# Attention layers of a graph network: the last two batches in another order, and the first table's small operations for groups of blocks

## The chip, the core and the metric

The kernel runs on one core of a Trainium2 chip. The metric is the device time of one execution in microseconds (us). Engines are called as in the profile: PE (matrix products and transposes), DVE, ACT, POOL, and SP, which only issues transfers; PEld is PE's weight load.

## What is computed

A graph network over 6250 nodes with 256 features and 100000 edges, sorted by destination, in four layers: a relational sum, a mean-neighbour layer with batch norm, three attention layers with four heads of 64 features, and a degree-normalised sum. Each is added to its input and normalised. The change touches the attention layers:

```
feat = (h @ W).reshape(N, H, D)
el = jnp.sum(feat * al[None], axis=-1)
er = jnp.sum(feat * ar[None], axis=-1)
e = jax.nn.leaky_relu(el[src] + er[dst], NEG_SLOPE)
m = jax.ops.segment_max(e, dst, num_segments=N)
ex = jnp.exp(e - m[dst])
den = jax.ops.segment_sum(ex, dst, num_segments=N)
a = ex / jnp.maximum(den[dst], 1e-9)
out = jax.ops.segment_sum(a[:, :, None] * feat[src], dst, num_segments=N)
```

## The kernel before

Nodes lie in 49 blocks of 128, edges in tiles of 128. A step is one tile against one block that it reaches: 830 steps, in 52 batches of 16 (numbered 0 to 51; the last has 14). Before the attention layers, `first_gat_table` makes the first table: a row of 260 values per node, for each head 64 features and one logit part `el`; the four values `er` of a node go to the tile `er_all`. Per block, DVE applies the batch norm (L1188, L1192, L1196), takes statistics (L1201, L1208), and makes the reciprocal deviation (L1214) and an offset (L1216) from a root by ACT (L1228). ACT then normalises the block (L1233), PE transposes it (L1259, L1260), ACT copies that (L1240), PE multiplies it by the weights (L1267), ACT copies the product out in three operations (L1247 to L1249), and SP stores it. Engines run in their own written order; semaphores hold them apart.

The attention layers a2, a3 and a4 are calls of `aggregate_gat`. POOL gathers a tile's 128 source rows for each step (L657), and does nothing else until its last gather. For each batch there is a chain that gives the weights: `el` is taken from the gathered rows (`logit_parts`, L1820), transposed (`turn`, L2019), scanned for running maxima within rows (`within_rows`, L1838 and L1839), over the rows' ends (`across_rows`, L1846 to L1856), and once more (`tops`, L1864 and L1867), with small transposes on PE between (`turn_ends`, `turn_carries`, `turn_tops`). A table of ones and zeros `hot_t` (of edges against nodes, transposed) times `er_all` gives `er` per edge (`er_of_edges`, four groups of four products, L2048, each after a load of block numbers into registers). DVE adds it up (`edge_sums`, L1872, and `logits`, L1877 to L1892), and ACT takes the exponential `ex` (L1992). Then the rows are multiplied by it, by ACT (L2007) and in the last two batches for ten of 16 steps by POOL (`weigh`, L1714). PE sums each step with a second one-hot table `hot` (L2084), and DVE adds the product to the block's row sums (`accumulate`, L1916). When a block goes on from one batch to the next, its sums are rescaled (`rescale`, L1903 and L1907) by a factor that PE spreads (`factor`, L2065) from DVE's `growth` (L1898).

The order is written out by hand: in batch k the steps' sums are interleaved with the chain of batch k + 1. `hot_t` is made by DVE (`edge_hots`, L1812), for batch 51 by POOL (L1728); `hot` is made by DVE in halves of eight steps (`one_hots`, L1803), for the second half of batch 50 and the first of batch 51 by POOL, one step at a time (L1722). Beside the sums, finished blocks are turned into the next layer's table (`next_attention`, `BesideLast`; the copies out are L1401 to L1403).

POOL's work behind its last gather, before:

```
pool.wait_ge(er_done, k)
nc.gpsimd.tensor_scalar(hot_t[:], dst_t[:, k % 2, :], iota_p[:], None, ALU.is_equal).then_inc(last_hott, 1)
weigh(KG - 2)
one_hots(KG - 2, 1)
one_hots(KG - 1, 0)
weigh(KG - 1)
```

## Time and profile before

| what | value |
|---|---|
| median of 3 runs | 6648.32 us (6646.89 to 6649.51) |
| profiled execution | 6665.68 us, its span 6663.9 us |
| mean granted clock of PE | 0.797 of full speed |
| busy share of the span: PE, DVE, ACT, POOL | 72%, 67%, 43%, 69% |
| first attention table | about 2332 to 2434 us |
| attention layers' gathers, first to last | 2434.7 to 3468.7, 3512.4 to 4549.3, 4595.3 to 5630.1 us |
| first gather of the layer behind the third attention | 5689.5 us |

Times in the rows are in us from the span's start, durations too; "idle before" is how long the engine had done nothing, with what ended that. The profiled execution carries 1.8 us around its span and is 17.4 us longer than the median of the timed runs.

### The profile page before, as it was taken

How to read it: one execution, taken by the hardware profiler on the slowest of the kernel's cores; microseconds unless marked ns; L12 is line 12 of the kernel's file. 1: busy time of each engine (PE TensorE's matmuls, PEld its weight loads, DVE VectorE, ACT ScalarE, POOL GpSimd, SP SyncE). 2: the span in 40 equal slices, each digit the busy share in tenths (PEclk: the TensorE clock that was granted, in tenths of full speed). 3: DMA queues.
4: the chain of work that ended last, by engine and by line, in shares of the span. 5: the costliest groups of instructions: out<-in, count | busy, mean ns of one | idle time of the engine just before them, and what ended most of it. 6: DMA issues, size and time to landing. Idle time of an engine off the chain costs nothing. (4 is left out here: it accounts for less than half of the span.)

```text
span 6663.9 us, 112652 instructions
## 1 busy us (share of the span) xinstructions
PE 4786.8 (72%) x16858; PEld 2829.6 (42%) x16858; DVE 4476.4 (67%) x11774; ACT 2887.4 (43%) x11591; POOL 4630.8 (69%) x4887
## 2 busy tenths in 40 slices
PE   9977777768777757777775777775776776676666
PEld 4444554544443434444443444443444444333333
DVE  5145656555555578888886888886888888555555
ACT  3310000000000067888875888885788887000000
POOL 0057777767777727777776777777777777677776
PEclk9988888777777777888786887887788778777777
DMA  6444444433333345555544555554555554344343
GB/s 205 157 138 123 121 122 121 120 106 108 108 108 108 102 142 142 143 141 145 140 117 134 142 141 145 141 140 147 139 141 141 145 140 113 103 114 115 114 115 105
DMA packets 440236, 865.44 MB, mean 130 GB/s; under 512 B 117294, under 2 KB 266183, under 8 KB 439531
## 3 DMA queue, kind: packets, MB, share of 16 engines
q0 software_dynamic: 228592, 629.90, 34.5%
q1 hardware_dynamic: 172032, 190.97, 9.0%
q10 hardware_dynamic: 38906, 37.37, 1.8%
q14 instruction: 532, 4.35, 0.2%
q8 instruction: 174, 2.85, 0.2%
HBM read 755.73 MB, written 102.10 MB: 129 GB/s over the span
## 5 line engine op out<-in xcount | busy, mean ns | idle before, releaser
L657 POOL DMA_INDIRECT rows_a<-table,rows_src x2454 | 2358.1, 961 | 884.4 <-issue 527.3
L834 PE MATMUL ps<-rows_a,hot_a 128*128 x4980 | 1905.8, 502 | 749.9 <-DMA rows_a<-table,rows_tile_a 345.6
L2007 ACT ACTIVATE rows_a<-rows_a,ex_a 128x64 f32<-128x64 f32 x9588 | 2321.2, 337 | 0.0
L2084 PE MATMUL ps<-rows_a,hot_a 128*128 128x260 f32 x4908 | 1821.2, 491 | 158.9 <-DVE agg L1916 145.2
L774 DVE TENSOR_TENSOR agg<-agg,ps 128x256 f32 (+1 forms) x2490 | 1045.7, 420 | 1232.7 <-PE ps L834 1173.8
L718 POOL DMA_INDIRECT rows_a<-table,rows_tile_a x1468 | 1395.2, 950 | 448.2 <-issue 226.6
L834 PEld LDWEIGHTS ps<-rows_a,hot_a 128*128 128x128 f32 x4980 | 1034.1, 238 | 1543.0 <-DVE agg L774 784.6
L1916 DVE TENSOR_TENSOR agg<-agg,ps 128x260 f32 x2490 | 1038.9, 417 | 319.9 <-PE ps L2084 133.6
L2084 PEld LDWEIGHTS ps<-rows_a,hot_a 128*128 128x128 f32 x4908 | 977.9, 231 | 448.9 <-issue 343.3
L718 POOL DMA_INDIRECT rows_a<-table,row x765 | 728.0, 952 | 233.5 <-issue 140.2
L2174 ACT ACTIVATE root_a<-mv_a,eps 128x1 f32<-128x1 f32 x49 | 14.4, 295 | 955.8 <-DVE mv_a L2197 955.8
L2019 PE MATMUL ps<-ident,el_a 128*64 128x128 f32 x156 | 57.8, 370 | 516.1 <-DVE fac_a L1903 503.5
L758 DVE TENSOR_TENSOR hot_a<-ps,dloc 128x1024 f32<-128x1024 f32 x312 | 379.6, 1217 | 0.0
L1803 DVE TENSOR_TENSOR hot_a<-ps,dloc 128x1024 f32<-128x1024 f32 x306 | 371.5, 1214 | 0.0
L630 PE MATMUL ps<-w,xt 128*128 128x512 f32 x784 | 348.6, 598 | 10.9 <-ACT xt L560 9.1
L1077 ACT ACTIVATE squares<-agg 128x256 f32<-128x256 f32 x49 | 20.4, 416 | 772.1 <-DVE agg L1111 772.1
L1812 DVE TENSOR_TENSOR hott_a<-dstt_a,ps 128x2048 bf16<-128x2048 bf16 x153 | 348.7, 2279 | 0.1
L1992 ACT ACTIVATE ex_a<-z_a 128x68 f32<-128x68 f32 x156 | 40.4, 259 | 626.4 <-DVE z_a L1892 626.4
L2048 PEld LDWEIGHTS ps<-er,hott_a 128*128 128x128 bf16 x2496 | 155.3, 107 | 340.4 <-issue 222.6
L2048 PE MATMUL ps<-er,hott_a 128*128 x2496 | 163.5, 174 | 178.4 <-issue 109.6
L2019 PEld LDWEIGHTS ps<-ident,el_a 128*64 128x64 f32 x156 | 19.4, 124 | 585.8 <-issue 550.9
L630 PEld LDWEIGHTS ps<-w,xt 128*128 128x128 f32 x784 | 146.5, 192 | 178.9 <-issue 165.5
(355 smaller groups left out, 4197.0 us busy)
## 6 DMA issues: line engine op xcount, KB each, us to landing
rows_a<-table SPq DMA_DIRECT2D x6528, 1.0 KB
dstt_a<-dloc_dram SPq DMA_DIRECT2D x156, 512.0 KB
own_a<-table SPq DMA_DIRECT2D x4608, 1.0 KB
table<-ob SPq DMA_DIRECT2D x48, 1024.0 KB
rows_a<-table,rows_src POOLq DMA_INDIRECT x2454, 2.8
rows_a<-table,rows_tile_a POOLq DMA_INDIRECT x1468, 2.8
table<-ob_n SPq DMA_DIRECT2D x98, 130.0 KB, 2.9
rows_a<-table,row POOLq DMA_INDIRECT x765, 2.9
```

The costliest lines, as they stand in the source:

```text
L630: mm = nc.tensor.matmul(ps[n][:, 0:512], xt[:, i % 2, h, :], w0[:, h, n * 512:(n + 1) * 512], start=h == 0, stop=h == 1)
L657: nc.gpsimd.indirect_dma_start(out=rows[:, n % ring, 0:width], out_offset=None, in_=table, in_offset=bass.IndirectOffsetOnAxis(ap=index[:, ...
L718: nc.gpsimd.indirect_dma_start(out=rows[:, t % TRING, 0:D], out_offset=None, in_=table, in_offset=bass.IndirectOffsetOnAxis(ap=at, axis=0) ...
L758: nc.vector.tensor_tensor(hot[:, m % nbuf], count.unsqueeze(1).to_broadcast([P, u8, P]), dloc[:, m * u8:(m + 1) * u8].unsqueeze(2).to_broa ...
L774: nc.vector.tensor_tensor(acc, acc, ps[n % banks][:, 0:width], ALU.add).then_inc(added, 1)
L834: nc.tensor.matmul(ps[n % banks][:, 0:width], hot[:, m % nbuf, j, :], mine[n % 4], start=True, stop=True).then_inc(step_done, 1)
L1803: nc.vector.tensor_tensor(hot[:, part * half:(part + 1) * half, :], count.unsqueeze(1).to_broadcast([P, half, P]), dloc[:, k * UG + part * ...
L1812: nc.vector.tensor_tensor(hot_t[:], dst_t[:, k % 2, :], lane.to_broadcast([P, UG * P]), ALU.is_equal).then_inc(hott_ready, 1)
L1916: nc.vector.tensor_tensor(acc, acc, ps[j % banks][:, 0:W4], ALU.add).then_inc(added, 1)
L2007: ins = nc.scalar.mul(a, a, ex[:, k % GV, s, h:h + 1])
L2048: ins = nc.tensor.matmul(er_bank[:, s * 3 * H:(s + 1) * 3 * H], hot_t[:, s * P:(s + 1) * P], er_rows[s % 4], start=True, stop=True)
L2084: nc.tensor.matmul(ps[j % banks][:, 0:W4], hot[:, j, :], step_rows(k, j), start=True, stop=True).then_inc(step_done, 1)
```

## The change

Five edits.

1. In `aggregate_gat`, POOL no longer makes parts of `hot`; DVE makes both halves of every batch. After its last gather POOL does `weigh(50)`, then `hot_t` of batch 51, then `weigh(51)`.
2. The loop over batches stops at batch 49, and batches 50 and 51 are written out. Within batch 49, `growth(50)` comes one step earlier, `factor(50)` three steps earlier, the factor is read (`read_factor`, split from `rescale`) after step 12, and `turn(51)` stands on PE ahead of step 15.
3. In batch 50 the chain of batch 51 stands further ahead among the steps on DVE and PE; the four groups of `er_of_edges(51)` stand together after step 7, and `logits(51)` before step 8.
4. In `first_gat_table` the root, the reciprocal and the offset are made once for a group of blocks: groups of 1, 2, 3, then 4 blocks, and 3 at the end, 14 in all. On ACT the root of the next group stands ahead of the normalising of the group's last block.
5. The weights' columns lie in the order of the table's row, so the product is copied out by two operations instead of three, in the first table and beside the attention layers. The weights come by two transfers instead of one, with 256-byte runs in SBUF.

```diff
-                    i = k - 6
-                    if 0 <= i < NB:
-                        dve.wait_ge(rooted, i + 1)
-                        if i >= B:
-                            dve.wait_ge(normed, i - B + 1)
-                        nc.vector.reciprocal(rs[:, i % B:i % B + 1], root[:, i % B:i % B + 1]).then_inc(inverse, 1)
...
+                    i = k - 5
+                    if 0 <= i < NB and i == groups[group_of[i]].stop - 1:
+                        g = group_of[i]
+                        dve.wait_ge(rooted, g + 1)
+                        nc.vector.reciprocal(rs[:, groups[g]], root[:, groups[g]]).then_inc(inverse, 1)
...
+                        if i == groups[group_of[i]].stop - 1 and group_of[i] + 1 < len(groups):
+                            roots(group_of[i] + 1)
+                        if i == groups[group_of[i]].start:
+                            act.wait_ge(offset, group_of[i] + 1)
...
-                        nc.scalar.copy(heads(ob[:, u, :])[:, :, 0:DH], heads(b[:, 0:D]))
-                        nc.scalar.copy(heads(ob[:, u, :])[:, :, DH:DH + 1].rearrange("p h o -> p (h o)"), b[:, D:D + H])
-                        nc.scalar.copy(er_all[:, i, :], b[:, D + H:wide]).then_inc(taken, 1)
+                            act.wait_ge(stored[i % B], 16 * (i // B))
+                        nc.scalar.copy(ob[:, i % B, :], ps[2 + i % 2][:, 0:W4])
+                        nc.scalar.copy(er_all[:, i, :], er_columns(ps[2 + i % 2])).then_inc(taken, 1)
...
+                weigh(KG - 2)
                 k = KG - 1
                 pool.wait_ge(flags[k % GV], k // GV * 64 + 64)
                 pool.wait_ge(er_done, k)
                 nc.gpsimd.tensor_scalar(hot_t[:], dst_t[:, k % 2, :], iota_p[:], None, ALU.is_equal).then_inc(last_hott, 1)
-                weigh(KG - 2)
-                one_hots(KG - 2, 1)
-                one_hots(KG - 1, 0)
                 weigh(KG - 1)
...
+                k, n = KG - 2, KG - 1
+                rescale(k, acc[0])
+                within_rows(n)
+                accumulate(k, 0, acc[0])
+                accumulate(k, 1, acc[1])
+                across_rows(n)
+                accumulate(k, 2, acc[2])
+                one_hots(k, 1)
+                accumulate(k, 3, acc[3])
+                acc = accs(k, 1)
+                tops(n)
+                for j in range(4, 8):
+                    accumulate(k, j, acc[j - 4])
+                acc = accs(k, 2)
+                edge_sums(n)
+                logits(n)
+                accumulate(k, 8, acc[0])
+                one_hots(n, 0)
+                accumulate(k, 9, acc[1])
+                growth(n)
```

DVE in the middle of the first table, before (one block and a half; `bn_t`, `cur` hold a block, `st_g` and `mv_g` its statistics):

```order
L1201 BN_STATS st_g<-cur 128x6
L1208 BN_AGGR mv_g<-st_g 128x2
L1214 RECIPROCAL rstd_g<-root_g 128x1
L1216 TENSOR_SCALAR off_g<-mv_g,rstd_g 128x1
L1188 TENSOR_TENSOR bn_t<-agg,gam 128x256
L1192 TENSOR_TENSOR bn_t<-bn_t,bet 128x256
L1196 SCALAR_TENSOR_TENSOR cur<-bn_t,cur 128x256
```

and now, with its own line numbers (L1205 to L1224 are the five operations of a block):

```order
L1205 TENSOR_TENSOR bn_t<-agg,gam 128x256
L1209 TENSOR_TENSOR bn_t<-bn_t,bet 128x256
L1213 SCALAR_TENSOR_TENSOR cur<-bn_t,cur 128x256
L1220 BN_STATS st_g<-cur 128x6
L1224 BN_AGGR mv_g<-st_g 128x2
L1229 RECIPROCAL rstd_g<-root_g 128x4
L1231 SCALAR_TENSOR_TENSOR off_g<-mv_g,rstd_g 128x4
L1205 TENSOR_TENSOR bn_t<-agg,gam 128x256
```

The reciprocal and the offset stood in every block; now they stand once in four, four columns wide.

POOL behind the gathers of one attention layer, before (`rows_a` are gathered rows, `hott_a` is `hot_t`, `hot_a` is `hot`):

```order
L657 DMA rows_a<-table,rows_src 128x260 x818
L1728 TENSOR_SCALAR hott_a<-dstt_a,iota_p 128x2048
L1714 TENSOR_TENSOR rows_a<-rows_a,ex_a 128x4x64 x10
L1722 TENSOR_SCALAR hot_a<-iota_f,dloc 128x128 x16
L1714 TENSOR_TENSOR rows_a<-rows_a,ex_a 128x4x64 x9
```

and now:

```order
L657 DMA rows_a<-table,rows_src 128x260 x818
L1730 TENSOR_TENSOR rows_a<-rows_a,ex_a 128x4x64 x10
L1737 TENSOR_SCALAR hott_a<-dstt_a,iota_p 128x2048
L1730 TENSOR_TENSOR rows_a<-rows_a,ex_a 128x4x64 x9
L1721 UNCONDITIONAL_BRANCH
```

The 16 one-hot operations are gone, and `hot_t` stands behind the ten weighings of batch 50.

PE in batch 50 of one attention layer, now (L2118 is a step's sum, L2072 `turn_carries`, L2077 `turn_tops`, L2091 one group of `er_of_edges`, the three rows ahead of each group its register load):

```order
L2072 MATMUL ps<-ident,flat_a 64x1 x2
L2118 MATMUL ps<-rows_a,hot_a 128x260 x3
L2077 MATMUL ps<-ident,fwd_a 128x64
L2118 MATMUL ps<-rows_a,hot_a 128x260 x2
L1715 TENSOR_LOAD block_of
L1716 ISA
L1718 ISA x2
L2091 MATMUL ps<-er,hott_a 128x12 x4
L1715 TENSOR_LOAD block_of
L1716 ISA
L1718 ISA x2
L2091 MATMUL ps<-er,hott_a 128x12 x4
```

Before, the first of the four groups stood ahead of step 1 and the others among steps 4 to 8, and `turn_tops` came after them; now all four stand behind `turn_tops` and step 7 (two of them are shown).

## Rows read from the trace of the kernel before

**Rows 1.** Profile page, costliest groups: line, operation, count, busy, mean ns, idle before.
```profile
L657 POOL DMA_INDIRECT rows_a<-table,rows_src x2454 | 2358.1, 961 | 884.4 <-issue 527.3
```
**Rows 2.** Timeline, DVE in the middle of the first table: start, duration.
```profile
2409.21 0.13 DVE L1214 RECIPROCAL rstd_g<-root_g 128x1 f32<-128x1 f32 x1
...
2409.51 0.41 DVE L1188 TENSOR_TENSOR bn_t<-agg,gam 128x256 f32<-128x256 f32 x1
...
2411.22 0.41 DVE L1188 TENSOR_TENSOR bn_t<-agg,gam 128x256 f32<-128x256 f32 x1
```
**Rows 3.** Timeline, ACT early in the first table, where it did not wait.
```profile
2358.59 0.64 ACT L1233 ACTIVATE cur<-cur,off_g,rstd_g 128x256 f32<-128x256 f32 x1
...
2359.90 0.67 ACT L1233 ACTIVATE cur<-cur,off_g,rstd_g 128x256 f32<-128x256 f32 x1
```
**Rows 4.** Windows in the first table: busy time of PE, PEld, DVE, ACT, POOL, then granted clock.
```profile
2350.00:2356.00 6.00, 5.80 (x17) 4.51 (x18) 5.89 (x25) 4.13 (x17) 0.00 (x0) 0.50 0.06 22
2370.00:2416.00 46.00, 35.56 (x162) 22.67 (x161) 45.08 (x188) 41.76 (x162) 0.00 (x0) 1.00 0.23 80
```
**Rows 5.** Timeline, the first table's early blocks on PE and its end.
```profile
2352.00 0.23 PEld L1259 LDWEIGHTS ps<-ident,cur 128*128 128x128 f32 x1
2354.19 0.23 PEld L1259 LDWEIGHTS ps<-ident,cur 128*128 128x128 f32 x1
...
2421.23 0.17 DVE L1208 BATCH_NORM_AGGREGATE mv_g<-st_g 128x2 f32<-128x6 f32 x1
...
2430.20 0.18 ACT L1249 COPY er_all<-ps 128x4 f32<-128x4 f32 x1
```
**Rows 6.** Timeline of POOL at the end of layer a2.
```profile
3468.73 5.49 POOL L1728 TENSOR_SCALAR hott_a<-dstt_a,iota_p 128x2048 bf16<-128x2048 bf16 x1
3474.65 5.95 POOL L1714 TENSOR_TENSOR rows_a<-rows_a,ex_a 128x256 f32<-128x256 f32 x10 [0.43 <-ACT ex_a L1992]
```
**Rows 7.** Timeline, a2: logits of batch 48 and of batch 50, DVE and ACT.
```profile
3430.30 0.35 DVE L1872 TENSOR_REDUCE er_a<-ps 128x64 f32<-128x192 f32 x1
...
3432.11 0.26 ACT L1992 ACTIVATE ex_a<-z_a 128x68 f32<-128x68 f32 x1 [3.02 <-DVE z_a L1892]
...
3470.03 0.35 DVE L1872 TENSOR_REDUCE er_a<-ps 128x64 f32<-128x192 f32 x1
...
3470.49 2.08 DVE L1877 TENSOR_TENSOR z_a<-el_a,er_a 128x64 f32<-128x64 f32 x1
...
3474.31 0.26 ACT L1992 ACTIVATE ex_a<-z_a 128x68 f32<-128x68 f32 x1 [5.60 <-DVE z_a L1892]
```
**Rows 8.** Timeline, a4: POOL's table and DVE's scan beside it.
```profile
5635.54 5.46 POOL L1728 TENSOR_SCALAR hott_a<-dstt_a,iota_p 128x2048 bf16<-128x2048 bf16 x1 [5.45 <-PE ps L2048]
...
5635.80 3.73 DVE L1867 TENSOR_TENSOR_SCAN fwd_a<-marks_a,init_a,back_a 64x128 f32<-64x128 bf16 x1
```
**Rows 9.** Timeline, exponentials of batches 51 (a2), 50 and 51 (a4), and a2's last accumulate.
```profile
3490.56 0.26 ACT L1992 ACTIVATE ex_a<-z_a 128x68 f32<-128x68 f32 x1 [2.59 <-DVE z_a L1892]
...
3504.34 0.43 DVE L1916 TENSOR_TENSOR agg<-agg,ps 128x260 f32 x1 [0.20 <-PE ps L2084]
...
5644.57 0.26 ACT L1992 ACTIVATE ex_a<-z_a 128x68 f32<-128x68 f32 x1 [7.14 <-DVE z_a L1892]
...
5662.95 0.26 ACT L1992 ACTIVATE ex_a<-z_a 128x68 f32<-128x68 f32 x1 [8.02 <-DVE z_a L1892]
```
**Rows 10.** Timeline, PE at the start of a4: the first and last of four groups.
```profile
4613.07 0.27 PE L2048 MATMUL ps<-er,hott_a 128*128 x4 [22.79 <-DVE hott_a L1812]
...
4615.86 0.27 PE L2048 MATMUL ps<-er,hott_a 128*128 x4 [0.60 <-issue]
```
**Rows 11.** Timeline, DVE in a2: two scans of batch 51's chain, and a half of `hot`.
```profile
3482.34 0.49 DVE L1850 TENSOR_TENSOR_SCAN carry_a<-whole_a,rowends_a 1x72 f32<-1x72 f32 x1
...
3485.93 0.48 DVE L1867 TENSOR_TENSOR_SCAN fwd_a<-marks_a,init_a,back_a 64x128 f32<-64x128 bf16 x1
...
3496.13 1.22 DVE L1803 TENSOR_TENSOR hot_a<-ps,dloc 128x1024 f32<-128x1024 f32 x1
```

More of the change, by code:

```diff
@@ L1173, in first_gat_table @@
         end = Layer1End(c)
-        wide = D + 2 * H
+        bounds = [0, 1, 3, *range(6, NB, B), NB]
+        groups = [slice(a, b) for a, b in zip(bounds, bounds[1:])]
+        group_of = {i: g for g, of in enumerate(groups) for i in range(of.start, of.stop)}
         with nc.Block() as block:
@@ L1182, in _ @@
                 end.dve(dve)
-                for k in range(NB + 7):
+                for k in range(NB + 6):
                     i = k
@@ L1973, in _ @@
-                    accumulate(k, 12, acc[0])
-                    if n and n + 1 < KG - 1:
+                        accumulate(k, 11, acc[3])
+                        acc = accs(k, 3)
+                        accumulate(k, 12, acc[0])
+                        read_factor(n)
+                    else:
+                        accumulate(k, 11, acc[3])
+                        growth(n)
+                        acc = accs(k, 3)
+                        accumulate(k, 12, acc[0])
                         edge_hots(n + 1)
-                    for j in range(13, live(k)):
-                        accumulate(k, j, acc[j - 12])
-                        if j == 14 and n:
-                            first = accs(n, 0)
+                    accumulate(k, 13, acc[1])
@@ new lines, in _ @@
+                acc = accs(k, 1)
+                tops(n)
+                for j in range(4, 8):
+                    accumulate(k, j, acc[j - 4])
+                acc = accs(k, 2)
+                edge_sums(n)
+                logits(n)
+                accumulate(k, 8, acc[0])
+                one_hots(n, 0)
+                accumulate(k, 9, acc[1])
+                growth(n)
+                accumulate(k, 10, acc[2])
+                accumulate(k, 11, acc[3])
+                acc = accs(k, 3)
@@ L1981, in _ @@
+                read_factor(n)
+                for j in range(12, 16):
+                    accumulate(k, j, acc[j - 12])
+                acc = accs(n, 0)
+                rescale(n, acc[0])
+                accumulate(n, 0, acc[0])
+                accumulate(n, 1, acc[1])
+                one_hots(n, 1)
+                for j in range(2, live(n)):
+                    if j % 4 == 0:
+                        acc = accs(n, j // 4)
+                    accumulate(n, j, acc[j % 4])
                 for j in range(live(KG - 1), UG):
@@ L2073, in sums @@
                             pe.wait_ge(weights_in, k + 1)
[L2074 to L2078 removed]
+                            pe.wait_ge(hot_ready, k * 2 + 1)
+                        if j == half:
+                            pe.wait_ge(hot_ready, k * 2 + 2)
                         if j in by_pool(k):
```

197 lines of the change are left out of this document (94 added, 103 removed).

## The prediction

> **What bounds the kernel now.** I read the costliest groups first. The reader should see that POOL issues 2454 gathers of 961 ns with 884.4 us of idle ahead of them, 527.3 of it "issue", in which it waits for nothing shown [rows 1]: in a2 a layer's 818 gathers lie between 2434.7 and 3468.7, 1.26 us apart, and POOL sets that pace by itself. The change touches none of these gathers, so whatever it does inside the layers up to batch 49 hides under them. The time can only move in two kinds of place where POOL gathers nothing: in the first attention table (once), and between the last gather and the last `accumulate` (three times). I then read the timeline of each.
>
> In the first table DVE is busy 45.08 of 46 us, PE 35.56 and ACT 41.76 [rows 4]: DVE bounds it. Its period is the distance of two L1188, 2409.51 to 2411.22 or 1.71 us; the reciprocal and the offset take 2409.21 to 2409.51 of it, 0.30 us [rows 2].
>
> At a layer's end the chain runs: logits of batch 50 to ex(50), the steps of batch 50 on PE and DVE beside the chain of batch 51, ex(51), and the tail of sums. In a2 ex(50) begins at 3474.31 [rows 7], ex(51) at 3490.56, and the last accumulate ends at 3504.77 [rows 9]; in a4 the two exponentials lie 18.38 us apart [rows 9]. POOL makes `hot_t` right behind its last gather, 3468.73 to 3474.22, and only then weighs [rows 6].
>
> **First table.** Removed on DVE: 49 blocks by 0.30 us, 14.7 us. Added: 14 groups by the same 0.30 (four columns instead of one in operations that are mostly fixed cost), 4.2 us. Sum −10.5 us, if nothing else becomes the bound. The new period is 1.71 − 0.30 + 0.30/4, about 1.49 us. PE needs 35.56/46 of 1.71, 1.32 us. ACT, unwaited, took 2358.59 to 2359.90 a block, 1.31 us [rows 3], and loses one copy and three quarters of a root: about 1.1 us by my estimate. Both stay under 1.49. The drain behind the last statistics took 2421.23 to 2430.38, 9.1 us [rows 5]; three blocks now wait for one root, but the root of the next group is ahead of the old group's last block, so I leave the drain as it is. Bounds: −8.5 if the drain grows by two blocks of ACT work, −11.5 if it shrinks by about a us. I take **−10.5**.
>
> **Ends of a2 and a3.** What becomes earlier: with `hot_t` behind the weighing, DVE's L1877 is no longer held. From the first of the logits to the exponential batch 48 took 1.81 us, batch 50 took 4.28, with L1877 stretched to 2.08 [rows 7]. So ex(50) begins at 3470.03 + 1.81 = 3471.84, 2.47 us earlier.
>
> What becomes later: `hot_t`. POOL weighs from about 3472.2 for 5.95 us, then makes the table for 5.49 [rows 6]: 3478.15 to 3483.6, 9.4 us later than before, and `er` of batch 51 hangs on it. Beside it DVE reaches the scan over rows' ends, L1850, which reads two operands in SBUF, by my count at about 3480.1. In a4 a scan of the same kind, issued 0.26 us behind the start of this table, lasted 3.73 us instead of 0.48 [rows 8, 11], to 5639.53: it got through some 3.5 us behind the table's start. The same here lets L1850 through at 3478.15 + 3.55 = 3481.7. The Trainium skill (SBUF — State Buffer, "SBUF: two separate sides") speaks against this order more strongly: DVE with two SBUF inputs and GpSimd share ports as a lock held for the whole instruction. Rows 8 differ, with about 4 us of a 5.46-us table to the scan's end; by the rule the scan would wait to 3483.6, 1.9 us later.
>
> From L1850 to the end of the scan L1867 it was 3482.34 to 3486.41, 4.1 us [rows 11]. The new order takes two accumulates out of that stretch and puts a half of `hot` in (1.22 us [rows 11]): 4.3, so the scans end at 3486.0. Then PE does `turn_tops`, two sums and the four groups of `er`. Alone, the groups follow each other by (4615.86 − 4613.07)/3 = 0.93 us [rows 10], since each waits for its register load ("issue"). Formerly three were spread among sums that waited anyway; now all stand in one row behind the scans: two sums of about 0.5 and four groups of 0.9 give 4.7 us, 3490.7. With 1.81 for the logits, ex(51) begins at 3492.5, against 3490.56: **+1.9 us**. Without the hold and with loads that run ahead it would be 3489.0, which is −1.6; with the lock to the table's end, 3494.4, +3.8.
>
> Behind ex(51) DVE now has more left: its half of `hot` for batch 51 (1.22 us), which POOL made before, and by the written order two accumulates of batch 50 more (0.43 each and a gap, about 0.5). That is 2.2 us in a tail of 14 us in which DVE and PE alternate with waits of some tenths. Part of it fits while rows are weighed: between +1.1 and +2.4 I take **+1.8**, nearer the upper end, as the tail is a chain of accumulates. Together **+3.7** for each of a2 and a3. The 16 one-hot operations that POOL loses give nothing, since POOL had waited for ex(51) with them done.
>
> **End of a4.** There DVE was held at its scan [rows 8] ahead of ex(50); that is gone, 3.73 − 0.48 or 3.25 us earlier. From ex(50) to ex(51) I take the 20.7 us of the above (3492.5 − 3471.84) for 18.38 [rows 9], +2.3, and +1.8 behind it: **+0.9**.
>
> **The rest at nothing.** The copies out in two operations run on ACT, beside gathers in a2 and a3; at a layer's end they save about 0.05 us behind the last accumulate. The weights' second transfer and short runs are done long before they are read, while the layer ahead still gathers; without that cover it would be a wait of a few us at the table's start. The factor's earlier place lies inside batch 49, under the gathers' end.
>
> **Sum.** −10.5 + 3.7 + 3.7 + 0.9 = −2.2 us. The profiled execution took 6665.68 us, so 6663.5 by the same profiling; it is 17.4 above the median 6648.32, hence a median of **6646**. A measurement of this kernel tells about 0.2%, 13.3 us, from no change. With the bounds of table and ends the forecast alone spans 6640 to 6655.
>
> **Rivals.** (1) *The table holds DVE to its end.* `hot_t` at its new place stops L1850 until 3483.6, 1.9 us per layer more, +5.7: **6652**. For it: L1877 was let go only some 3.8 us into the 5.49-us table [rows 6, 7], so the hold is most of it. Against it: neither there nor in rows 8 was it all. This is what the page named above would have; its chance is 0.15.
>
> (2) *The ends gain.* DVE's scan comes just outside the table, the register loads run ahead while PE waits for weighed rows, and the added half table fits in DVE's gaps. Then ex(51) is at 3489.0, the tail's +1.8 shrinks to nearly nothing, each end gives −1.4, −4.2 in all, and with the table −14.7: **6634**. For it: the chain's steps do stand further ahead in DVE's order. Against it: four groups in a row have nothing to hide behind [rows 10]. Chance 0.15.
>
> (3) *Slower: PE's clock.* In the first table PE had a granted clock of 0.50 at first (1.2 GHz), where it was busy 5.80 of 6 us, and 1.00 (2.4 GHz) later [rows 4]. At the lower level a block took it 2352.00 to 2354.19, 2.19 us [rows 5]. If the pauses at each group's root keep the clock there, PE and not DVE bounds the 38 blocks from 2356 to 2421 (65 us by 1.71): 38 × (2.19 − 1.71) = +18.3 instead of −10.5. With the ends' +8.3: 6648.3 + 26.6 = **6675**. It decides if PE's clock stays at 0.50 for most of the table. Against it: at that clock PE needs 2.19 of a 1.49-us period, so it is never idle, and in that condition the clock rose before [rows 4]. Chance 0.04.
>
> **How the numbers follow.** The forecast has 0.66, the rivals 0.15, 0.15 and 0.04. The bound for faster is 6635.0: just over half of rival 2 and a sliver of the forecast, 0.14. Slower, above 6661.6: rival 3 and a sliver, 0.05. Same: 0.81. The range reaches from rival 2's centre, 6634, to 6657, which takes in rival 1 with the bounds of the ends.
>
> **What would show it.** Right: in the first table a DVE period of 1.49 us and an end near 2420; POOL's `hot_t` starting 6.3 us behind ex(50); the scan over rows' ends (L1850, now L1856) stretched over a us beside it; `er` groups 0.9 us apart right behind `turn_tops`, and 20.7 us from ex(50) to ex(51). Wrong: a scan unstretched or er groups closer than 0.5 us (rival 2), a scan that ends with the table (rival 1), a clock of 0.50 beyond the table's first third (rival 3), or a gather's pace other than 1.26 us, which I exclude.

## The result, and the profile after

The changed kernel took 6662.78 us (median of 12 runs, 6660.16 to 6668.77), the kernel before 6647.38 (12 runs): a ratio of 1.0023 [1.0014, 1.0032], **15.4 us slower**. The forecast of 6646 and its range, 6634 to 6657, missed it.

The traced execution of the change took 6661.80 us, its span 6660.0, close to its median. The trace of before, on which the rows ahead rest, was 17 us above its own median: the gathers of a2 lay over 1033.0 us there. A second trace of the kernel before (6645.46, span 6643.7) has 1028.4, the change 1030.6, and is the one compared with from here on. Its lines are those of the kernel before.

The gathers kept their cost. Costliest groups of the profile page after, columns as in [rows 1]:

```profile
L657 POOL DMA_INDIRECT rows_a<-table,rows_src x2454 | 2346.8, 956 | 881.5 <-issue 534.3
```

**The first table did what was forecast.** DVE in its middle and at its end, after (start, duration; compare [rows 2, 5]):

```profile
2387.46 0.42 DVE L1205 TENSOR_TENSOR bn_t<-agg,gam 128x256 f32<-128x256 f32 x1
...
2393.08 0.14 DVE L1229 RECIPROCAL rstd_g<-root_g 128x4 f32<-128x4 f32 x1
...
2393.34 0.42 DVE L1205 TENSOR_TENSOR bn_t<-agg,gam 128x256 f32<-128x256 f32 x1
...
2404.43 0.30 DVE L1224 BATCH_NORM_AGGREGATE mv_g<-st_g 128x2 f32<-128x6 f32 x2
...
2408.10 0.31 ACT L1240 ACTIVATE root_g<-mv_g,eps 128x3 f32<-128x3 f32 x1
2408.45 0.18 DVE L1229 RECIPROCAL rstd_g<-root_g 128x3 f32<-128x3 f32 x1 [3.72 <-ACT root_g L1240]
...
2415.84 0.17 ACT L1263 COPY er_all<-ps 128x4 f32<-128x4 f32 x1
```

Four blocks take 2387.46 to 2393.34, 5.88 us or 1.47 a block, against 1.71. The last root comes on ACT 3.4 us behind the last statistic, because ACT still normalises earlier blocks; so the drain (last statistic to last copy) is 2404.73 to 2416.01, 11.3 us against 9.0. From the table's start (POOL's memset of `er_all`) to the first gather of a2 it was 102.0 us, and is 94.0, 8.1 less before rounding. The windows (columns as in [rows 4]) show PE at full clock almost from the start:

```profile
2350.00:2356.00 6.00, 5.86 (x29) 4.21 (x28) 5.97 (x23) 5.26 (x19) 0.00 (x0) 0.96 0.26 88
```

**The ends of the layers lost it three times over.** From the start of a layer's last gather to the start of the next layer's first, in us (before is the second trace; the last column ends where the last `accumulate` starts):

| end of | before | now | ex(50) behind last gather | ex(50) to ex(51) | ex(51) to last accumulate |
|---|---|---|---|---|---|
| a2 | 45.7 | 53.2 | 6.9, now 4.9 | 16.2, now 21.7 | 13.8, now 18.4 |
| a3 | 46.7 | 51.2 | 6.9, now 4.4 | 16.4, now 22.3 | 14.9, now 16.5 |
| a4 | 58.9 | 70.6 | 14.5, now 15.5 | 16.7, now 22.7 | 14.5, now 19.5 |

The three ends add 23.8 us; with −8.1 for the table that is 15.7, against 15.4 measured. (In a4 2.3 us of it are the last gather's, which came sooner: a4's gathers took 1030.2 us for 1032.5. From ex(49), which is free of that, the three ends are 7.5, 4.6 and 9.7 us longer.) Timeline of a2 before, second trace: PE, ACT and DVE behind ex(50):

```profile
3463.73 0.26 ACT L1992 ACTIVATE ex_a<-z_a 128x68 f32<-128x68 f32 x1 [5.44 <-DVE z_a L1892]
...
3463.87 0.68 PE L2084 MATMUL ps<-rows_a,hot_a 128*128 128x260 f32 x2 [2.61 <-DVE agg L1916]
3464.76 0.38 PE L2065 MATMUL ps<-am_a,hot_a 1*128 1x4 f32 x2 [0.21 <-DVE am_a L1898]
...
3468.77 0.40 DVE L1838 TENSOR_TENSOR_SCAN fwd_a<-marks_a,ps 64x128 f32<-64x128 bf16 x1
```

and after:

```profile
3455.91 0.26 ACT L2035 ACTIVATE ex_a<-z_a 128x68 f32<-128x68 f32 x1 [3.14 <-DVE z_a L1898]
...
3458.09 0.58 PE L2101 MATMUL ps<-am_a,hot_a 1*128 1x4 f32 x2 [4.41 <-DVE am_a L1904]
3458.59 1.24 PE L2118 MATMUL ps<-rows_a,hot_a 128*128 128x260 f32 x2
3459.62 1.97 PE L1393 MATMUL ps<-wg,xt_n 128*128 128x264 f32 x4
...
3459.87 0.42 DVE L1924 TENSOR_TENSOR agg<-agg,ps 128x260 f32 x1 [1.51 <-PE ps L2118]
...
3461.99 5.46 POOL L1737 TENSOR_SCALAR hott_a<-dstt_a,iota_p 128x2048 bf16<-128x2048 bf16 x1
...
3462.49 0.43 DVE L1924 TENSOR_TENSOR agg<-agg,ps 128x260 f32 x1 [2.13 <-PE ps L2118]
...
3464.76 1.24 DVE L1915 TENSOR_TENSOR agg<-agg,fac_a 128x260 f32 x1
3465.92 0.40 DVE L1844 TENSOR_TENSOR_SCAN fwd_a<-marks_a,ps 64x128 f32<-64x128 bf16 x1
...
3467.77 0.30 DVE L1856 TENSOR_TENSOR_SCAN carry_a<-whole_a,rowends_a 1x72 f32<-1x72 f32 x1
...
3473.76 0.28 PE L2091 MATMUL ps<-er,hott_a 128*128 x4 [0.63 <-issue]
3474.64 0.27 PE L2091 MATMUL ps<-er,hott_a 128*128 x4 [0.60 <-issue]
3475.51 0.27 PE L2091 MATMUL ps<-er,hott_a 128*128 x4 [0.60 <-issue]
...
3475.82 0.36 DVE L1878 TENSOR_REDUCE er_a<-ps 128x64 f32<-128x192 f32 x1 [1.97 <-PE ps L2091]
```

Before, the first scan of batch 51 starts 5.0 us behind ex(50), now 10.0. PE stands at `factor(50)` (L2101) until ex(50) has given `growth`; three sums, the product of `next_attention` and `turn(51)` are queued behind it. When PE goes on its clock is down, as the windows after say (columns as in [rows 4]):

```profile
3456.00:3460.00 4.00, 1.92 (x5) 1.67 (x6) 2.25 (x6) 3.30 (x14) 3.74 (x7) 0.55 0.01 2
3460.00:3464.00 4.00, 4.00 (x13) 2.99 (x12) 1.21 (x4) 2.37 (x11) 4.00 (x5) 0.60 0.10 33
...
3472.00:3476.00 4.00, 2.17 (x21) 1.58 (x22) 1.92 (x6) 0.00 (x0) 0.00 (x0) 0.68 0.00 0
3476.00:3480.00 4.00, 3.21 (x9) 1.99 (x9) 3.79 (x13) 2.65 (x12) 2.02 (x4) 0.50 0.00 0
3480.00:3484.00 4.00, 4.00 (x11) 3.25 (x12) 1.03 (x4) 1.04 (x5) 3.15 (x6) 0.54 0.02 4
```

L1393 takes 1.97 us for the 1.05 that it took before (L1376 there), and DVE waits 1.51 and 2.13 us for sums. The last two rows lie in the tail behind ex(51): PE had little to do in the row of `er` groups (2.17 of 4 us) and came out of it at half clock. Before, the clock was low behind ex(50) too (0.75 and 0.50 from 3464 to 3472, second trace), but 1.00 from 3476 to 3484, around ex(51).

### The profile page after: what moved, and what is told of

Read it like the earlier page. It is cut to its first block and busy times, and to the rows that moved or that the text cites. A ratio compares the mean times of both kernels' runs of the same rounds, so it can differ in the third digit from the quotient of the medians.

```text
span 6660.0 us, 112274 instructions
## 1 busy us (share of the span) xinstructions
PE 4756.1 (71%) x16858; PEld 2822.8 (42%) x16858; DVE 4462.8 (67%) x11716; ACT 2868.8 (43%) x11409; POOL 4583.2 (69%) x4839
## 5 line engine op out<-in xcount | busy, mean ns | idle before, releaser
L834 PE MATMUL ps<-rows_a,hot_a 128*128 x4980 | 1884.1, 498 | 771.8 <-DMA rows_a<-table,rows_tile_a 339.3
L2118 PE MATMUL ps<-rows_a,hot_a 128*128 128x260 f32 x4908 | 1812.0, 490 | 149.9 <-DVE agg L1924 137.2
L2118 PEld LDWEIGHTS ps<-rows_a,hot_a 128*128 128x128 f32 x4908 | 978.6, 230 | 436.4 <-issue 332.1
L2091 PEld LDWEIGHTS ps<-er,hott_a 128*128 128x128 bf16 x2496 | 153.5, 106 | 341.7 <-issue 227.8
L2091 PE MATMUL ps<-er,hott_a 128*128 x2496 | 163.4, 174 | 180.5 <-issue 112.8
L2062 PEld LDWEIGHTS ps<-ident,el_a 128*64 128x64 f32 x156 | 19.5, 125 | 581.1 <-issue 546.6
```

What stands on the lines that cost most here:

```text
L834: nc.tensor.matmul(ps[n % banks][:, 0:width], hot[:, m % nbuf, j, :], mine[n % 4], start=True, stop=True).then_inc(step_done, 1)
L2091: ins = nc.tensor.matmul(er_bank[:, s * 3 * H:(s + 1) * 3 * H], hot_t[:, s * P:(s + 1) * P], er_rows[s % 4], start=True, stop=True)
L2118: nc.tensor.matmul(ps[j % banks][:, 0:W4], hot[:, j, :], step_rows(k, j), start=True, stop=True).then_inc(step_done, 1)
```

## The experiments

The kernel before had medians of 6645.6 to 6661.2 us in the sessions, so a run is compared by its ratio to the kernel before of its own session. "Gaps" are last gather to next first gather at the ends of a2, a3 and a4, from one trace of each (those of e2 and e9 are the slowest of their runs). The numbers e1 to e17 are those that the expectations use.

| run | gaps, us | ratio [95%] |
|---|---|---|
| e1: before again (one run) | 45.7, 46.7, 58.9 | |
| the change | 53.2, 51.2, 70.6 | 1.0023 [1.0014, 1.0032] |
| e2: table alone | 46.1, 48.0, 61.9 | 0.9986 [0.9977, 0.9995] |
| e3: PE kept busy | 52.9, 51.6, 69.5 | 1.0021 [1.0012, 1.0030] |
| e4: factor late | 52.4, 52.8, 69.3 | 1.0025 [1.0016, 1.0034] |
| e5: `hot_t` on DVE | 52.3, 52.2, 70.0 | 1.0019 [1.0010, 1.0028] |
| e6: factor late, `hot_t` on DVE | 48.8, 51.2, 68.8 | 1.0008 [0.9999, 1.0017] |
| e7: `er` spread | 51.5, 54.3, 69.7 | 1.0020 [1.0011, 1.0029] |
| e8: table, old ends, `hot_t` on DVE | 46.0, 47.3, 63.2 | 0.9993 [0.9984, 1.0002] |
| e9: late, on DVE, halves on POOL | 49.7, 50.1, 63.9 | 1.0010 [1.0000, 1.0019] |
| e10: the same with `er` spread | 52.1, 50.1, 67.1 | 1.0015 [1.0006, 1.0024] |
| e11: table alone, smaller last groups, `hot_t` in four | 50.7, 50.9, 61.0 | 0.9994 [0.9985, 1.0003] |
| e12: on DVE, PE busy | 50.2, 48.8, 68.0 | 1.0010 [1.0001, 1.0019] |
| e13: late, on DVE, halves, `er` spread, PE busy | 51.9, 51.5, 63.7 | 1.0011 [1.0002, 1.0020] |
| e14: table alone, PE busy in the ends | 44.7, 45.5, 61.0 | 0.9990 [0.9981, 0.9999] |
| e15: **the same, PE busy through a4** | 44.0, 46.0, 50.4 | **0.9980 [0.9971, 0.9989]** |
| e16: on DVE, PE busy, `er` spread | 49.3, 50.3, 65.5 | 1.0005 [0.9996, 1.0014] |
| e17: the change, PE busy through a4 | 53.8, 51.6, 58.0 | 1.0011 [1.0002, 1.0020] |

### Which part costs: the kernel before again, and the table alone

The first is the kernel before, unchanged. The second keeps edits 4 and 5 and takes edits 1 to 3 back:

```diff
-                weigh(KG - 2)
                 k = KG - 1
...
                 nc.gpsimd.tensor_scalar(hot_t[:], dst_t[:, k % 2, :], iota_p[:], None, ALU.is_equal).then_inc(last_hott, 1)
+                weigh(KG - 2)
+                one_hots(KG - 2, 1)
+                one_hots(KG - 1, 0)
                 weigh(KG - 1)
```

> The kernel before once more, unchanged, for a trace from the same chip as the ones it is compared with. Both theories below expect the same of it: in the first trace of before the gathers came 1.2545 us apart and in the trace of the change 1.2506, and if that lies in the chip and not in the kernel, this trace has 1.2506 too, a time within 3 us of the 6647.4 median, and gaps between a layer's last gather and the next layer's first one like those of the first trace (43.7 us behind a2, 46.0 behind a3, 59 to 63 behind a4).

> Edits 4 and 5 alone (first table by groups, two copies out), the ends as before. Theory A, that the ends of the attention layers lose all of what the table gains and more: 8.5 us under before, as the profile of the change shows for the table (93.9 us from its start to the first gather, 102.4 before), so a ratio near 0.9987. Rival, that the table's edits cost something elsewhere (the second transfer and the short runs of the weights, in each layer): at or above before, ratio 1.0000 or more.

The table alone was 9.2 us faster than before (6637.67 against 6646.87). Against it the three ends of the change cost 1.0023 − 0.9986, 0.0037 of 6647 or 25 us: the loss is theirs.

### PE's clock, or the wait at the factor

Two edits of the change. One puts products without use into PE's order, behind the sums named, so that PE does not stand still (`warm(k, j, m)` waits for DVE's accumulate j and then makes m products of the identity in a bank that is free):

```diff
                         sums(k, 9, 12)
+                        warm(k, 12, 16)
                         factor(n)
...
                 sums(k, 0, 2)
+                warm(k, 2, 6)
                 turn_ends(n)
...
                     er_of_edges(n, q, er_rows(n, q))
+                    warm(k, 8, 2)
```

The other puts growth and factor back to where they stood before, and `turn(51)` to just ahead of batch 50's first sum (before, it stood just behind it):

```diff
-                        sums(k, 9, 12)
-                        factor(n)
-                        sums(k, 12, 15)
-                        turn(n + 1)
-                        sums(k, 15, 16)
...
+                    sums(k, 9, 15)
+                    factor(n)
+                    sums(k, 15, 16)
```

> The change, with 35 useless products of 128 columns added on PE in its waits: 16 ahead of the factor of batch 50, 6, 3 and 2 ahead of turn_ends, turn_carries and turn_tops, 2 behind each of the four er groups, 2 ahead of the factor of batch 51. They add work and take none away. Theory A (PE's granted clock falls to 0.5 in those waits and the sums behind them run at half pace, in the chain and again in the tail): the clock stays at 1.0 through most of the end, each end gets 3 to 6 us shorter, 9 to 18 us in all against the change, so 6645 to 6654. Theory B (the waits themselves and DVE's added work are the cost, the clock only follows): no gain, up to 5 us slower than the change, 6662 to 6668.

> The change with its edit 2 undone: in batch 49 the growth and the factor of batch 50 and turn of batch 51 stand as late as before, and the factor is read behind all of batch 49's sums. Theory C (in the new order PE waits at the factor of batch 50 for ex(50) with four sums of batch 49 behind it, which holds up the chain of batch 51): the scans of batch 51 begin about 5 us behind ex(50) instead of 10, the ends get 3 to 5 us shorter each, 9 to 15 us in all against the change, 6648 to 6654. Rival (the four sums have to wait for their turn in any order): within 3 us of the change, or slower by the later turn of batch 51.

Neither helped: 1.0021 and 1.0025. Why is in the timelines of a2. With PE kept busy (ex(50) at 3453.56), DVE and POOL:

```profile
3459.64 5.46 POOL L1737 TENSOR_SCALAR hott_a<-dstt_a,iota_p 128x2048 bf16<-128x2048 bf16 x1
...
3460.05 3.60 DVE L1915 TENSOR_TENSOR agg<-agg,fac_a 128x260 f32 x1
3463.57 0.40 DVE L1844 TENSOR_TENSOR_SCAN fwd_a<-marks_a,ps 64x128 f32<-64x128 bf16 x1
```

With the factor late (ex(50) at 3451.89):

```profile
3457.06 0.41 DVE L1844 TENSOR_TENSOR_SCAN fwd_a<-marks_a,ps 64x128 f32<-64x128 bf16 x1
...
3458.15 5.46 POOL L1737 TENSOR_SCALAR hott_a<-dstt_a,iota_p 128x2048 bf16<-128x2048 bf16 x1
...
3459.24 4.39 DVE L1852 COPY rowends_a<-carry_a 1x4 f32<-1x4 f32 x1
3461.81 1.82 DVE L1853 COPY rowends_a<-ps 1x128 f32<-1x128 f32 x1
3463.67 0.30 DVE L1856 TENSOR_TENSOR_SCAN carry_a<-whole_a,rowends_a 1x72 f32<-1x72 f32 x1
```

In the first, DVE reaches the rescaling (L1915) 6.5 us behind ex(50), and POOL's `hot_t` then holds it: 3.60 us for an operation of 0.43. The scan again starts 10.0 us behind ex(50). In the second the scan starts after 5.2 us, and DVE is stopped one step later, at a copy (L1852), until `hot_t` ends at 3463.61. In the change itself PE's wait let 2.8 us of `hot_t` pass before DVE came, so DVE was held by only 0.8 us there (L1915, 1.24 for 0.43). Each wait, then, may hide the other, and taking away one alone gives nothing.

### hot_t on DVE

If that is so, taking both away must pay. Here DVE makes the table of batch 51 as it does the others:

```diff
-                k = KG - 1
-                pool.wait_ge(flags[k % GV], k // GV * 64 + 64)
-                pool.wait_ge(er_done, k)
-                nc.gpsimd.tensor_scalar(hot_t[:], dst_t[:, k % 2, :], iota_p[:], None, ALU.is_equal).then_inc(last_hott, 1)
...
                         read_factor(n)
+                        edge_hots(n + 1)
```

It was run in the change, with the factor late as well, in the change with PE kept busy, and (in the old place, behind step 12) in the table alone.

> The change with hot_t of batch 51 made by DVE, behind the reading of batch 50's factor, as for the other batches, and not by POOL. Theory D: two things hold up the chain of batch 51 at once, PE's wait and low clock ahead of the scans, and POOL's hot_t, which holds DVE until some 4 us after its own start; taking away one leaves the other. Then this alone gains what was seen as DVE's hold, 0.8, 1.6 and 1.4 us in the three ends, some 4 us, less what DVE's own 2.3 us costs: 6657 to 6662. Theory E (hot_t's late place is the whole cost): 4 us or more in each end, 6651 or less.

> The change with both undone: the factor late as in e4, and hot_t of batch 51 made by DVE. Theory D: with both holds gone the scans of batch 51 pass about 5 to 6 us behind ex(50), so ex(51) comes 17 to 18.5 us behind ex(50) instead of 22, each end is 3 to 5 us shorter, 6648 to 6654. Rival (DVE's added 2.3 us stands in the chain and takes the place of the hold): within 4 us of the change, 6659 or more.

> As e5 (hot_t of batch 51 on DVE, the factor early), with the useless products of e3 on PE. Theory A with D: the clock's fall and hot_t's hold hid each other, so that e3 alone and e5 alone gave 3 us each; with both gone the chain is 2.4 to 3 us shorter in each end than in e5 and the tail 0 to 2 us, 7 to 12 us under e5, which stood 12.6 over before: 1 to 6 over before. Rival (the early factor's wait itself and not the clock costs): within 4 us of e5.

> A version that may beat both: edits 4 and 5 (the first table), the ends as before, but hot_t of batch 51 made by DVE instead of POOL. The hold on L1877 and L1892 (2.5 us in each of a2 and a3, 3.2 us in a4) goes, DVE has 2.3 us more in each end where it waits for PE part of the time. Theory D: ex(50) 2.5 us earlier, the chain behind it up to 2 us later, so 0 to 6 us under the table alone: 6632 to 6638. Rival (DVE's work stands in the chain): at or above the table alone, 6638 to 6642.

Alone it gave 1.0019, inside the change's interval; with the factor late 1.0008, and with PE kept busy 1.0010, 9 or 10 us better than the change. **Each of the two waits hid the other:** `hot_t` has to go, and with it either the early factor or the half clock behind it. In the old order it gave nothing (0.9993 against 0.9986): ex(50) came 2.2 us sooner, and ex(51) 2.8 later behind it (19.1 us for 16.2), where DVE's own 2.27 us for the table now stand. The a2 windows of the run with PE kept busy (columns as in [rows 4]) have no low clock left; a2's tail is 16.5 us there:

```profile
3460.00:3464.00 4.00, 3.46 (x21) 2.52 (x20) 3.34 (x7) 2.89 (x13) 1.56 (x3) 1.00 0.10 33
3464.00:3468.00 4.00, 3.24 (x19) 2.68 (x20) 3.83 (x13) 0.00 (x0) 0.00 (x0) 1.00 0.01 2
...
3476.00:3480.00 4.00, 2.52 (x13) 2.07 (x12) 2.77 (x7) 2.91 (x13) 4.00 (x8) 1.00 0.00 0
```

Of the tail's 4.6 us in a2, then, 1.9 are the clock (DVE's two waits for sums behind ex(51), 1.51 and 1.49 in the change, are 0.78 and 0.36 here, and the same two in e3, which differs from the change by the products alone), and 2.7 stay with the added half of `hot` and the two accumulates. In e3 and here the tails of a2 and a3 are all 16.5 us.

### What is left: the row of er, and the halves of hot

These undo parts singly and together: `er` spread among the sums, in the change; the halves of `hot` on POOL, in the kernel with the factor late and `hot_t` on DVE; both; both with PE busy; and `er` spread in the kernel with `hot_t` on DVE and PE busy.

```diff
-                for q in range(4):
-                    er_of_edges(n, q, er_rows(n, q))
...
+                sums(k, 3, 4)
+                er_of_edges(n, 0, er_rows(n, 0))
+                sums(k, 4, 5)
+                er_of_edges(n, 1, er_rows(n, 1))
```

```diff
                 weigh(KG - 2)
+                one_hots(KG - 2, 1)
+                one_hots(KG - 1, 0)
                 weigh(KG - 1)
...
-                one_hots(k, 1)
...
-                one_hots(n, 0)
```

> The change with the four er groups of batch 51 spread on PE: behind steps 3, 4, 5 and 6 instead of in a row behind step 7. The prediction's view, that the row of four costs about 2.5 us in each end because each waits for its register load: DVE's wait of 2 us ahead of the logits of batch 51 goes, the ends are 1.5 to 2.5 us shorter, 4.5 to 7.5 us in all, 6655 to 6658. Rival (the groups cost nothing, because the sums would be late anyway): within 2 us of the change.

> As e6 (factor late, hot_t of batch 51 on DVE), and POOL makes the two halves of hot again, between its two weighings: DVE has 2.4 us less in each end. Theory F: in the tail DVE's accumulates are the chain, so each end is shorter by 1.2 us (the half of batch 51, behind ex(51)) to 2.4 us; against e6, which stood 6.1 us over before, 3.6 to 7 us less: between 1 us under before and 2.5 over it. Rival (DVE's halves lie in its waits): within 2 us of e6.

> As e9, and the four er groups spread on PE behind steps 3, 4, 5 and 6 as in e7. Theory G (the new ends lose by four edits that each stand in the chain: the factor's place, hot_t on POOL behind the weighing, the halves on DVE, the er groups in a row): with all four undone nothing of the ends' loss is left, and what the table gains shows, 4 to 9 us under before. Rival: the order itself, more of batch 51's chain ahead of batch 50's sums, costs or gives something of its own; then the time is over 2 us from the table alone (9.2 us under before).

> As e10 (all four edits of the ends undone, only the order of DVE's and PE's steps new), with 31 useless products on PE in its waits: 3 ahead of the factor of batch 50, 14 ahead of turn of batch 51, 3 ahead of turn_carries and turn_tops each, 8 ahead of the factor of batch 51. Theory H: the loss that was left in e10 is PE's clock, which stood at 0.5 for some 16 us of each end there; then PE's sums run at full pace, each end is 3 to 6 us shorter, 9 to 18 us in all under e10 (10.5 over before): between 1 over before and 7 under it. Rival I: the new order itself costs it (turn of batch 51 ahead of batch 50's sums, its scans ahead of the accumulates); then the clock changes little, within 4 us of e10.

> As e12 (hot_t of batch 51 on DVE, PE kept busy; 6.0 over before), with the er groups spread as in e7. Theory J: e7's gain was hidden because its sums then ran at half clock; with the clock kept, the 2.2 us that DVE waits for the row of er groups in e12 goes, some 2 us shorter in each end, 4 to 7 us under e12: 1 under before to 2 over it. Rival: what DVE waits for there is the sums, not the groups; within 2 us of e12.

None of it paid: 1.0020, 1.0010, 1.0015, 1.0011 and 1.0005 (against 1.0010 without the spreading, inside the interval; a2's ex(50) to ex(51) fell from 20.0 to 19.2). In the third PE's granted clock was 0.50 in a2 from 3460 to 3476; in the fourth PE's added products overshot, and DVE waited 1.74 us for `turn`.

About 15 us of the change's ends are left (1.0008 against 0.9986). Two rows of the table say where most of them lie. e8 and e10 both have `hot_t` on DVE, the halves of `hot` on POOL and the factor in its old place; they differ in the written order of the steps of batches 50 and 51 on DVE and PE alone (what remains of edit 3). They stand at 0.9993 and 1.0015, 15 us apart, and their gaps add up to 156.5 and 169.3 us; of the 12.8 us between them 11.8 lie between ex(51) and the last accumulate. DVE in a2, from ex(51) to the rescaling ahead of batch 51's sums, in e8 (ex(51) at 3474.63):

```profile
3478.69 0.60 DVE L1919 TENSOR_TENSOR agg<-agg,fac_a 128x260 f32 x1
```

and in e10 (ex(51) at 3476.96):

```profile
3479.97 0.43 DVE L1930 TENSOR_TENSOR agg<-agg,ps 128x260 f32 x1 [1.60 <-PE ps L2122]
...
3483.17 0.42 DVE L1930 TENSOR_TENSOR agg<-agg,ps 128x260 f32 x1 [1.81 <-PE ps L2122]
...
3485.34 0.43 DVE L1921 TENSOR_TENSOR agg<-agg,fac_a 128x260 f32 x1 [0.53 <-DVE agg L1930]
```

That is 4.1 us against 8.4, with eight accumulates of batch 50 in it instead of six; behind it the two are alike. This stretch takes 4.0 to 4.4 us at all 21 ends of the seven traces in the old order, and 5.9 to 10.6 at all 36 of the twelve in the new one. In a2, second trace of before and the change:

```profile
3484.02 0.60 DVE L1907 TENSOR_TENSOR agg<-agg,fac_a 128x260 f32 x1
```

```profile
3486.48 0.43 DVE L1915 TENSOR_TENSOR agg<-agg,fac_a 128x260 f32 x1 [0.53 <-DVE agg L1924]
```

with ex(51) at 3479.95 and 3477.64: 4.1 and 8.8 us. Where PE is kept busy it is 7.0 (e3, e12 and e16, in a2 and a3). So the new order, with `logits(51)` ahead of batch 50's last eight sums, leaves more behind ex(51), and ex(51) itself did not come sooner for it (20.3 us behind ex(50) in e10's a2, 19.1 in e8's). How much of the 15 us is the order itself and how much the half clock that comes with it is not separated: e13 keeps PE busy, but its clock still falls to 0.71 behind ex(51) and its time (1.0011) can't be told from e10's. DVE's wait of 2.0 us for the `er` row was not brought back either.

### A better kernel

Three tries from the table alone. The first makes the last groups of the table smaller and cuts `hot_t` into four pieces on POOL, so that DVE may get in between. The second adds products without use to PE's order at the ends. The third adds 12 more ahead of every `turn` in a4. The last run puts those 12 into the change.

```diff
-        bounds = [0, 1, 3, *range(6, NB, B), NB]
+        bounds = [0, 1, 3, *range(6, 43, B), 45, 47, 48, NB]
...
-                nc.gpsimd.tensor_scalar(hot_t[:], dst_t[:, k % 2, :], iota_p[:], None, ALU.is_equal).then_inc(last_hott, 1)
+                for q in range(4):
+                    cols = slice(q * 4 * P, (q + 1) * 4 * P)
+                    ins = nc.gpsimd.tensor_scalar(hot_t[:, cols], dst_t[:, k % 2, cols], iota_p[:], None, ALU.is_equal)
+                ins.then_inc(last_hott, 1)
```

```diff
                     sums(k, 0, 1)
+                    if n and name == "a4":
+                        warm(n, 12)
+                    elif n == KG - 1:
+                        warm(n, 6)
                     if n:
                         turn(n)
...
+                    if n == KG - 2:
+                        sums(k, 9, 14)
+                        warm(n + 1, 8)
+                        sums(k, 14, 15)
```

> A version that may beat both: the table alone (e2), with smaller groups at the end of the table (3, 2, 1 and 1 blocks instead of 4 and 3), and with POOL's hot_t of batch 51 in four instructions of 512 columns instead of one of 2048, in its old place. The table's drain of 11.3 us goes to 9.5 or less, so the table from its start to the first gather takes 91.5 to 92.5 us instead of 93.4. For hot_t: if DVE is held by each instruction of POOL until that ends, it gets in between the four and ex(50) comes up to 2 us earlier in a2 and a3; if one DVE operation is held by each in turn, nothing changes. In all 1 to 6 us under the table alone.

> The table alone (e2) with the ends as before, and useless products on PE there: 8 ahead of step 14 of batch 49, 6 ahead of turn of batch 51. If the clock's fall costs something in the old ends too (0.5 from some 8 to 16 us behind the last gather), each is 1 to 2 us shorter, 3 to 6 us in all under the table alone (9.2 under before). Rival: there the sums at half pace lie beside the chain; within 2 us of the table alone.

> As e14, and in the third attention layer 12 useless products ahead of turn in every batch. There a batch takes 20.09 us where 16 gathers take 20.01, and PE waits 3.4 us ahead of each turn and runs at 0.5 behind it. Theory H: at full clock the chain of a4 keeps up with the gathers, ex(50) comes some 7 us behind the last gather as in a2 and a3, not 14 to 17, and 6 to 12 us are gained over e14. Rival (DVE sets the pace in a4): within 2 us of e14.

> The change itself, with 12 useless products on PE ahead of turn in every batch of the third attention layer up to 49, nothing added in the ends behind. In e15 the same products brought the last gather of a4 and ex(50) as near as in the other layers and its gap from 61 to 50.4 us. Theory K: the change's loss in a4 is the same as in a2 and a3, and the 70 us gap there is this lag and nothing of the change: the gap goes to 52 to 56 us, a time 5 to 12 us under the change (15.4 over before). Rival: a4's loss has a cause of its own (DVE's work for the last table), and the gap stays over 60.

The smaller groups shortened the drain from 11.3 to 8.6 us, but from the table's start to the first gather it was 93.3 us for 93.4: no gain. The four pieces made the ends worse (gap of a2 50.7 us). The timeline of DVE and POOL there:

```profile
3449.05 6.53 POOL L1746 TENSOR_SCALAR hott_a<-dstt_a,iota_p 128x512 bf16<-128x512 bf16 x4
...
3455.28 6.04 DVE L1843 COPY el_a<-mneg 128x8 f32<-128x8 f32 x1
3455.56 5.74 POOL L1730 TENSOR_TENSOR rows_a<-rows_a,ex_a 128x256 f32<-128x256 f32 x10
```

A copy of eight columns stood until POOL's ten weighings were over (3461.32 and 3461.30); PE's factor then waited 6.53 us for the growth behind it.

Products at the ends alone changed nothing that the times show (0.9990). With those ahead of every turn in a4 the kernel has the lowest ratio of all, 0.9980, 13 us faster than before and 4 us faster than e14 of the same session (6641.48 and 6645.69); its interval still overlaps that of the table alone. What they do is in a4's steady batches. Before, second trace:

```profile
5572.15 0.39 PE L2019 MATMUL ps<-ident,el_a 128*64 128x128 f32 x1 [3.40 <-DVE fac_a L1903]
...
5592.14 0.27 PE L2019 MATMUL ps<-ident,el_a 128*64 128x128 f32 x1 [3.40 <-DVE fac_a L1903]
```

```profile
5572.00:5576.00 4.00, 3.23 (x12) 1.92 (x13) 3.31 (x8) 4.00 (x18) 3.09 (x3) 0.50 0.77 240
5576.00:5580.00 4.00, 4.00 (x21) 2.69 (x21) 3.52 (x16) 4.00 (x18) 2.92 (x4) 0.64 0.40 104
```

and with the products:

```profile
5586.53 0.27 PE L2035 MATMUL ps<-ident,el_a 128*64 128x128 f32 x1 [0.73 <-DVE fac_a L1919]
```

```profile
5584.00:5588.00 4.00, 2.54 (x24) 2.18 (x23) 3.27 (x11) 3.97 (x14) 3.09 (x3) 1.00 0.69 230
5588.00:5592.00 4.00, 3.36 (x21) 2.15 (x20) 3.72 (x13) 4.00 (x18) 3.04 (x4) 1.00 0.60 175
```

In the two batches of a4 shown PE waits 3.40 us for the factor to be read, and goes on at half clock. From a4's first gather to ex(49) it was 1025.65 us before, 1025.49 in the change and 1025.65 with PE busy in the ends alone, while the gathers themselves took 1030.2 to 1032.5: in a4 the chain and not POOL set the pace. With the products it is 1020.4 (and 1019.2 in the change), though the gathers took longer there, 1036.6 and 1035.3. In the change that gives 1.0011 and a gap of 58.0 us, where 52 to 56 was expected. From ex(49) to the next layer's first gather it is 74.1 us there, against 66.5 with the old ends: those of the change cost 7.6 us in a4 without this lag, and 7.5 with it (75.35 against 67.84 in e2; 9.7 against the second trace of before).

## Why the prediction was wrong, point by point

**The table: right.** The period was 1.47 us (1.49 foretold), PE's clock did not stay low (rival 3), and the term came out at −8.1 to −8.5 instead of −10.5, at or just past the bound that was given for a longer drain. ACT, which I had put at 1.1 us a block (1.19 over the last eight), runs behind DVE and holds the last group's root.

**The failed step: "The factor's earlier place lies inside batch 49, under the gathers' end."** It was costed at nothing, and nothing was said of what is queued behind it. `factor(50)` needs ex(50), which comes 4.9 us behind the last gather; nothing covers it. PE waits 4.41 us in front of three sums and `turn(51)`, and goes on at half clock. The pair of runs that moved it back shows its share: with `hot_t` out of the way, the later factor is worth 7 to 8 us (1.0008 against 1.0019); without, nothing. Products in PE's waits, with the factor still early, have nearly the same ratio there (1.0010, in another session), so a good part of it seems to be the clock.

**ex(50) earlier: right** in a2 and a3, by 2.0 and 2.5 us (2.47 foretold). In a4 I took 3.25 us off for the scan that is no longer held. Against the trace that this was read from it is right: ex(49) to ex(50) 23.57 us, now 20.25, 3.3 less. But the hold depends on which operation DVE has reached when `hot_t` starts: in the second trace it fell on L1877 and L1892 and cost only 1.0 (21.31 us from ex(49) to ex(50)), while e2, e14 and e15, with the old ends, have 22.7 to 23.1. **What was wrong in a4** is that its chain keeps its own pace and ends behind the gathers: "POOL sets that pace by itself" holds for a2 and a3 and not for a4.

**ex(50) to ex(51): 20.7 foretold, 21.7, 22.3 and 22.7 found**, but mostly by another way. The hold by `hot_t` that was to add the most fell on the rescaling (L1915, 0.8 to 1.6 us) and was mostly hidden by PE's wait. `hot_t` started 6.1 us behind ex(50) as foretold (6.3), but DVE came to the scan over rows' ends (L1856) only when it was over, and the scan took 0.30. An unstretched scan had been named as the sign of rival 2, and what it came with was the opposite. The `er` groups were 0.87 us apart as foretold, and DVE waits 1.97 for them; but spreading them gained nothing in the change (1.0020), so their price is not shown. In a4 I had taken 18.38 us for the old distance from one trace; the five others with the old ends and POOL's `hot_t` have 16.1 to 17.3. That the sum came within 1 to 2 us is luck.

**The tail, the second step that failed, was mis-sized:** +1.8 foretold in each end (at most +2.4), 5.4 in all; it measured +4.6, +1.7 and +5.0, 11.3 in all. In a2 2.7 of it is that work with DVE's waits in it, and 1.9 is PE's clock, which fell during the `er` row. In a3 the clock was back sooner; the +1.7 there looks like my figure only because the second trace of before has 14.9 us in a3, where a2 has 13.8 and so have e8 and e14 in both layers. From 13.8 to the 16.5 of a tail at full clock it is 2.7 in a3 too. Where it comes from is the stretch from ex(51) to the rescaling, 4.1 us before and 7.0 with PE kept busy: I had counted 2.2 us of operations that moved behind ex(51) and let part of them fit into waits; nothing fitted, and the waits for PE's sums grew.

Over a2, a3 and a4 the terms foretold were 3.7, 3.7 and 0.9, those found 7.5, 4.6 and 11.8 (9.7 from ex(49)). **The rivals:** the hold to the table's end (1) is real, as the run with the late factor shows, but on a copy and not on the scan, and only when PE's wait is gone. That ends gain (2) was wrong. The clock (3) was looked for in the table, where PE had no pause, and not behind the new wait, where PE had one and its clock fell; what it costs there shows only with `hot_t` out of the way (1.0010 against 1.0019).

## What to carry to other kernels

When an operation is moved ahead of others on an in-order engine, look at what it waits for and not at where it stands: if its input comes late, everything behind it is late, and here PE went on at half clock (0.55 and 0.60). When the next batch's chain is put ahead of this batch's sums, count what is then left behind the point that all wait for, waits included: here 4.1 us became 7.0 at full clock. Two holds that overlap in time hide each other, so an experiment that removes one and shows nothing clears neither; remove them in pairs. An engine that "sets the pace" must be shown to do so in each layer, by measuring from something that the other engine does.

## What the runs showed of the hardware

How POOL's `hot_t` held DVE depended on DVE's operation. In the ten traces in which POOL makes it in one piece, every stretched operation with two inputs in SBUF was done 1.45 to 1.66 us before `hot_t` ended, about 4 us into it: the scan of [rows 8], L1877 of the logits, and the multiply of the rescaling (3463.65 against 3465.10 with PE kept busy, 3466.00 against 3467.45 in the change). Copies and other operations of one SBUF input were held to its very end (3463.63 against 3463.61), and in one run through ten operations of POOL in a row (6.04 us for eight columns). The Trainium skill (SBUF — State Buffer, "SBUF: two separate sides") has the shared ports locked for a whole instruction, whichever engine starts first, for operations with two inputs in SBUF as for those in a 2-port mode. The copy agrees; the two-input operations do not: the multiply was done 1.45 us before the table.

PE's granted clock was 0.50 and 0.64 in the two rows behind a single wait of 3.4 us (a4 before), and 0.55 and 0.60 in the row with a wait of 4.4 us and the one behind it (a2 in the change). It was not free even in the kernel before: twelve products without use per batch, in PE's wait of 3.4 us, took some 5 us off a4 (1025.65 to 1020.4 us).
